# Projection stage of a metaformer layer: gate logits in two PSUM banks in turn, and each block's channel copy ahead of the next block's square root

## The chip, the cores and the metric

One NeuronCore of a Trainium2 chip runs the whole layer as one program. The metric is the device time of one execution in microseconds (us). Five engines work side by side, each through its own instruction stream in program order, and wait for each other by semaphores: PE (TensorE, matmuls; its weight loads are shown apart as PEld), DVE (VectorE), ACT (ScalarE), POOL (GpSimd) and SP (SyncE, which here issues DMAs).

## The reference

The input is 256 channels by 4096 tokens. Cut to what matters here:

```python
x = x + conv(_ln_c(x))            # 8 heads of attention over 4096 tokens, then the projection w_proj
t = tokens(x)                     # [4096, 256]
xf = layernorm(t)                 # mean and variance over the 256 channels
gate_logits = xf @ Wg + bg        # [4096, 8]
top_w, top_i = top_k(gate_logits, 2)
top_w = softmax(top_w)
out = t + sum over the 2 experts of  top_w * (gelu(xf @ W1[e] + b1[e]) @ W2[e] + b2[e])
```

## The kernel before

The program has three phases, one after the other: the queries, keys and values (`qkv_phase`), attention with all that stands between it and the experts (`back_phase`), and the experts (`expert_phase`). The change lies in the second phase, in the stage between the last attention head and the choice of experts. We call it the projection stage.

That stage goes through eight blocks of 512 tokens, b = 0 to 7 (`HEADS` in the code), each of four slices of 128 tokens (`TS`). A block passes through this chain:

1. PE `project(b)` (L943): eight matmuls with `w_proj` into `ps_x`, two banks for each of two buffers.
2. DVE `residual(b)` (L1058): adds the input block (L1064), then statistics per token: four `bn_stats` (L1069) and four `bn_aggr` into `moments` (L1075).
3. ACT `deviation(b)` (L1011): the square root of the variance, `std` (L1015).
4. DVE `normalize(b)` (L1078): a reciprocal (L1081) and four multiplications into `x_tok` (L1087). SP stores `x_tok` to memory.
5. PE `turn(b)` (L953): eight transposes (L959) of `x_tok` into `ps_t`, two banks, of which there is one set only.
6. ACT `channels(b)` (L1017): one copy of `ps_t` into `x_chan` (L1021), two buffers.
7. PE `gate(b)` (L963): eight matmuls (L969), each with eight output columns, of `x_chan` with `w_gate` into `ps_g`, which is bank 6.
8. DVE `add_bias(b)` (L1091): `ps_g` plus the bias into `logits` (L1093).

Beside this chain ACT and DVE split the first expert's weights into a high and a low part in four pieces, in blocks 3 to 6: ACT writes the high part (`split`, L1028 or L1031), then DVE the low part (L1101 or L1105). After block 7 DVE chooses the two best experts: `choose` (L1134) first for blocks 0 to 6 together (28 slices, from L1138 to L1150), and then, after `add_bias(7)`, for block 7. From there on it works out the table of slots with PE and ACT (L1185 to L1237), and the expert phase starts.

Nothing schedules this but the order in which the code is written, engine by engine. PE takes for b = 3 to 7 `project(b)`, `turn(b - 1)`, `gate(b - 2)`, and then

```python
            gate(HEADS - 2)
            turn(HEADS - 1)
            gate(HEADS - 1)
```

DVE takes `residual(b)`, `normalize(b)`, `add_bias(b - 2)`, a piece of the split, and at the end `add_bias(6)`, `choose` for blocks 0 to 6, `add_bias(7)`, `choose` for block 7. ACT takes `deviation(b)` and then `channels(b - 1)`. A gate waits for `chan_copied` and, as there is one bank for it, for `logits_ready` of the block before.

Bank 7, the second bank of the change, is `ps_den` in attention (L525). Its last reader is `norm` of the last head (L677), called as `last_norm()` on DVE just ahead of `add_bias(0)`; it counts `out_ready` up to `HEADS * SB`.

Of the kernel before, what the change touches and what calls it, by code (L numbers as in the profile page):

```python
# [15 lines left out]
HEADS = 8  # L16
D = C // HEADS
E = 8
# [3 lines left out]
P = 128  # L22
# [465 lines left out]
SB = HW // (QB * TB)  # L488
TS = TB // P
# [254 lines left out]
def back_phase(nc, x_rows, w_proj_t, Wg, bg, W1, b1, W2, b2, qk_dram, shift_dram, tok_dram, out_dram, v_sb, k_rows,  # L744
# [14 lines left out]
    with ExitStack() as ctx:  # L759
# [7 lines left out]
        psum = ps("psum", [P, 8, TB], F32)  # L767
        with ExitStack() as attention_only:
            sb_early, _, _ = allocators(nc, attention_only)
            probs = sb_early("probs", [P, 6, QB * TB], F32)  # L770
            group_sum = sb_early("group_sum", [P, 2, QB * TB], F32)
# [3 lines left out]
        x_chan = sb("x_chan", [P, 2, CC, TB], F32)  # L775
# [4 lines left out]
        logits = sb("logits", [P, NT, E], F32)  # L780
# [41 lines left out]
        w_proj, w_gate, b_gate, dump_zero = late.w_proj, late.w_gate, late.b_gate, late.dump_zero  # L822
# [3 lines left out]

        ps_x = psum[:, 0:4].rearrange("p (u a) t -> p u (a t)", u=2).rearrange("p u (s c) -> p u s c", s=TS)
        ps_t = psum[:, 4:6]
        ps_g = psum[:, 6, 0:TS * E].rearrange("p (s e) -> p s e", s=TS)
        ps_before = psum[:, 0, 0:NT * E].rearrange("p (n e) -> p n e", e=E)  # L830
        ps_total = psum[:, 1, 0:NT * E].rearrange("p (n e) -> p n e", e=E)
        ps_tab = psum[:, 2, 0:N_COLS]
# [23 lines left out]
        logits_ready = sem("logits_ready")  # L856
# [16 lines left out]
        attn_sync, attn_tensor, attn_scalar, attn_vector, scores_done, products_done, o_copied, out_ready = attention(  # L873
            nc, sem, psum, ident, ones, qk_dram, shift_dram, v_sb, k_rows, q_rows, probs, group_sum, out_raw, den_raw,
            rden, out_all, (consts_set, ident_set))
# [61 lines left out]
        @block.tensor  # L937
        def _(pe):
            last_denominators, last_turn_denominators, last_turn = attn_tensor(pe)
            pe.wait_ge(w_proj_loaded, DMA)  # L940
            pe.wait_ge(w_gate_loaded, 2 * DMA)

            def project(b):  # L943
                pe.wait_ge(out_ready, SB * (b + 1))
                if b >= 2:
                    pe.wait_ge(res_ready, b - 1)
                for s in range(TS):
                    for c in range(CC):
                        mm = nc.tensor.matmul(ps_x[:, b % 2, s], out_all[:, c, b, s], w_proj[:, c],
                                              start=c == 0, stop=c == CC - 1)  # L950
                mm.then_inc(sum_ready, 1)

            def turn(b):  # L953
                pe.wait_ge(tok_ready, b + 1)
                if b > 0:
                    pe.wait_ge(chan_copied, b)
                for s in range(TS):
                    for c in range(CC):
                        mm = nc.tensor.transpose(ps_t[:, c, s * P:(s + 1) * P], x_tok[:, b % 2, s, c * P:(c + 1) * P],  # L959
                                                 ident[:])  # L960
                mm.then_inc(chan_ready, 1)

            def gate(b):  # L963
                pe.wait_ge(chan_copied, b + 1)
                if b > 0:
                    pe.wait_ge(logits_ready, b)
                for s in range(TS):
                    for c in range(CC):
                        mm = nc.tensor.matmul(ps_g[:, s], x_chan[:, b % 2, c, s * P:(s + 1) * P], w_gate[:, c],  # L969
                                              start=c == 0, stop=c == CC - 1)  # L970
                mm.then_inc(gate_ready, 1)

            project(0)
            last_denominators()
            project(1)
            last_turn_denominators()
            turn(0)
            project(2)
            last_turn()
            turn(1)  # L980
            pe.wait_ge(o_copied, HEADS * SB)
            gate(0)
            for b in range(3, HEADS):
                project(b)
                turn(b - 1)
                gate(b - 2)
# [4 lines that stand above are left out]
            for part in range(2):  # L991
                tiles = slice(0, NT - TS) if part == 0 else slice(NT - TS, NT)
                pe.wait_ge(both_ready, part + 1)
                nc.tensor.matmul(ps_before[:, tiles], before[:], both[:, tiles], start=True, stop=True)
                nc.tensor.matmul(ps_total[:, tiles], ones_r[:], both[:, tiles], start=True, stop=True
                                 ).then_inc(sums_ready, 1)
            for i in range(NP2):
                if i % HOT == 0:
                    pe.wait_ge(hot_ready, i // HOT + 1)
                    pe.wait_ge(col_tok_ready, i // HOT + 1)  # L1000
                mm = nc.tensor.matmul(ps_tab[:], row_hot[:, i % RING], col_tok[:, i % RING], start=i == 0,
                                      stop=i == NP2 - 1)
                if i % HOT == HOT - 1:
                    mm.then_inc(hot_used, 1)

        @block.scalar
        def _(act):
            attn_scalar(act)
            act.wait_ge(eps_set, 1)

            def deviation(b):  # L1011
                act.wait_ge(moments_ready, b + 1)
                if b > 0:
                    act.wait_ge(rstd_ready, b)
                nc.scalar.activation(std[:], moments[:, :, 1:2], ACT.Sqrt, bias=eps_t[:]).then_inc(std_ready, 1)  # L1015

            def channels(b):  # L1017
                act.wait_ge(chan_ready, b + 1)
                if b >= 2:
                    act.wait_ge(gate_ready, b - 1)  # L1020
                nc.scalar.activation(x_chan[:, b % 2], ps_t[:], ACT.Copy).then_inc(chan_copied, 1)  # L1021

            def split(piece):
                if piece == 0:
                    act.wait_ge(weights_loaded, 2 * DMA)
                n = piece % 2
                if piece < 2:
                    nc.scalar.activation(w1_first[:, HIGH, n], w1_raw[:, n], ACT.Copy).then_inc(weights_high, 1)  # L1028
                else:
                    rows = slice(n * HJ // 2, (n + 1) * HJ // 2)  # L1030
                    nc.scalar.activation(w2_first[:, HIGH, rows], w2_raw[:, rows], ACT.Copy).then_inc(weights_high, 1)  # L1031

            deviation(0)
            for b in range(1, HEADS):
                deviation(b)
                channels(b - 1)
                if 3 <= b < 7:
                    split(b - 3)
            channels(HEADS - 1)
            act.wait_ge(gap_ready, 1)  # L1040
            nc.scalar.activation(e_gap[:], gap[:], ACT.Exp).then_inc(e_gap_ready, 1)
            for piece in range(NP2 // HOT):
                act.wait_ge(col_ready, piece + 1)
                if piece >= PIECES:
                    act.wait_ge(hot_used, piece - PIECES + 1)
                for i in range(piece * HOT + 1, (piece + 1) * HOT):
                    last = nc.scalar.activation(col_tok[:, i % RING], col_hot[:, i % RING], ACT.Copy,
                                                scale=tok_f[:, i // NT, i % NT:i % NT + 1])
                last.then_inc(col_tok_ready, 1)

        @block.vector
        def _(dve):
# [37 lines left out]

            def add_bias(b):  # L1091
                dve.wait_ge(gate_ready, b + 1)
                nc.vector.tensor_tensor(logits[:, b * TS:(b + 1) * TS], ps_g[:],  # L1093
                                        b_gate[:].rearrange("p (s e) -> p s e", s=1).to_broadcast([P, TS, E]),
                                        ALU.add).then_inc(logits_ready, 1)

# [62 lines left out]
            normalize(2)  # L1159
            last_norm()  # L1160
            add_bias(0)
            for b in range(3, HEADS):
                residual(b)
                normalize(b)
                add_bias(b - 2)
                if 3 <= b < 7:
                    split(b - 3)
                if b == 4:
                    constants()
            add_bias(HEADS - 2)  # L1170
            dve.wait_ge(logits_ready, HEADS - 1)
            choose(slice(0, NT - TS))
# [436 lines left out]
```

## Time and profile before

| what | value |
|---|---|
| median of 3 runs | 1812.67 us (1812.36 to 1813.53) |
| the profiled execution | 1813.2 us, of which its instructions span 1811.4 us |
| PE busy | 1745.8 us, 96% of the span |
| DVE busy | 1466.9 us, 81% |
| ACT busy | 1340.4 us, 74% |
| mean granted TensorE clock | 0.977 |
| projection stage and choice, from the first residual to the last choice | 1256.4 to 1320.3 us of the span |

The busy shares are means over stages with different limits, and they say little about this change: the stage in question is some 64 us of 1811. All times below are microseconds from the start of the span of the profiled execution.

### The profile page before, as it was taken

Reading aid. Unit: us, or ns where it says so; the run is one execution under the profiler, and the core shown is the slowest. Engines: PE = TensorE matmul, PEld = TensorE weight load, DVE = VectorE, ACT = ScalarE, POOL = GpSimd, SP = SyncE. Lnnn points to the kernel's source line nnn. Section 1 sums busy time; section 2 is a strip of 40 time slices with the busy share of each in tenths; the row PEclk is TensorE's granted clock in tenths of the full one; section 3 lists DMA queues with packets and bytes.
Section 4 is the critical chain, followed back from the end, with each engine's and each line's share of the span. In section 5 each row is a group of like instructions: output and inputs, shape, how many; then the busy total and the mean of one; then the engine's idle time right before and its main releaser. Section 6 shows DMA issues by size and latency. Waiting matters only on the chain. (4 is left out here: it accounts for less than half of the span.)

```text
span 1811.4 us, 30489 instructions
## 1 busy us (share of the span) xinstructions
PE 1745.8 (96%) x11438; PEld 1079.2 (60%) x11439; DVE 1466.9 (81%) x1315; ACT 1340.4 (74%) x1808; POOL 238.1 (13%) x242
## 2 busy tenths in 40 slices
PE   8978999999999999999999999999869999999997
PEld 6863444444444444444444444444859999999997
DVE  6877999999999999999999999999865555555543
ACT  4547889888888888888888898886246655555543
POOL 3000000000000000000000000000004544445544
PEclk9999999999999999999999999999959999999999
DMA  3663002002002002002002002003514433344223
GB/s 110 209 211 90 6 1 65 6 1 65 6 1 62 10 1 60 12 1 57 14 1 56 15 1 83 1 1 100 180 29 112 94 65 76 80 93 93 44 44 41
DMA packets 59742, 99.56 MB, mean 55 GB/s; under 512 B 11061, under 2 KB 41525, under 8 KB 58165
## 3 DMA queue, kind: packets, MB, share of 16 engines
q1 hardware_dynamic: 45244, 78.21, 14.8%
q0 software_dynamic: 14400, 20.01, 7.0%
q8 instruction: 65, 1.06, 0.3%
q14 instruction: 33, 0.27, 0.1%
HBM read 59.75 MB, written 35.29 MB: 52 GB/s over the span
## 5 line engine op out<-in xcount | busy, mean ns | idle before, releaser
L663 ACT ACTIVATE probs<-psum 128x1024 f32<-128x1024 f32 x1024 | 967.7, 1036 | 129.6 <-PE psum L571 121.3
L698 DVE TENSOR_TENSOR group_sum<-group_sum,probs 128x2048 f32<-128x2048 f32 x416 | 953.4, 2292 | 41.9 <-ACT probs L663 1.9
L571 PE MATMUL psum<-q_rows,k_rows 128*128 128x512 f32 x2048 | 594.6, 418 | 11.1 <-POOL ident L923 10.9
L571 PEld LDWEIGHTS psum<-q_rows,k_rows 128*128 128x128 f32 x2048 | 350.9, 189 | 372.0 <-ACT probs L663 302.9
L583 PE MATMUL psum<-probs,v_tokens 128*32 128x512 f32 x4096 | 513.1, 601 | 0.0
L1468 ACT ACTIVATE h_raw<-ps_h,b_cur 128x256 f32<-128x256 f32 x296 | 122.3, 464 | 173.3 <-PE ps_h L1416 173.3
L583 PEld LDWEIGHTS psum<-probs,v_tokens 128*32 128x32 f32 x4096 | 99.0, 109 | 222.8 <-issue 169.2
L1519 DVE TENSOR_TENSOR h_parts<-h_raw,h_parts 128x512 fp32r<-128x512 f32 x148 | 102.5, 692 | 130.4 <-ACT h_parts L1473 130.3
L1370 POOL DMA_INDIRECT out<-y,s_cols x74 | 120.8, 1633 | 63.2 <-DVE y L1534 39.6
L926 POOL MEMSET dump_zero<- 128x512 f32 x1 | 0.5, 530 | 970.2 <-PE psum L571 970.2
L1416 PE MATMUL ps_h<-xt_parts,w_first 128*128 128x256 f32 x960 | 120.3, 285 | 2.0 <-DVE xt_parts L1506 1.6
L1416 PEld LDWEIGHTS ps_h<-xt_parts,w_first 128*128 128x128 f32 x960 | 117.9, 191 | 2.7 <-issue 2.6
L1428 PE MATMUL ps_y<-w_first,h_parts 128*128 128x256 f32 x960 | 118.0, 282 | 0.0
L1428 PEld LDWEIGHTS ps_y<-w_first,h_parts 128*128 128x128 f32 x960 | 114.4, 188 | 0.0
L698 DVE TENSOR_TENSOR group_sum<-probs 128x2048 f32<-128x2048 f32 x48 | 109.7, 2285 | 5.6 <-ACT probs L663 5.6
L1416 PE MATMUL ps_h<-xt_parts,w_parts 128*128 128x256 f32 x816 | 100.7, 282 | 0.0
L1428 PE MATMUL ps_y<-w_parts,h_parts 128*128 128x256 f32 x816 | 100.6, 283 | 0.0
L1473 ACT ACTIVATE h_parts<-h_raw 128x512 fp32r<-128x512 f32 x148 | 93.6, 632 | 7.6
L1416 PEld LDWEIGHTS ps_h<-xt_parts,w_parts 128*128 128x128 f32 x816 | 99.0, 189 | 0.0
L1428 PEld LDWEIGHTS ps_y<-w_parts,h_parts 128*128 128x128 f32 x816 | 97.5, 189 | 0.0
L1530 DVE TENSOR_TENSOR y_bias<-ps_y,b_all 128x512 f32<-128x512 f32 x37 | 25.5, 690 | 82.2 <-PE ps_y L1428 82.2
L1348 POOL DMA_INDIRECT x_slots<-tok,g_cols x74 | 75.8, 1024 | 42.2 <-POOL g_cols L1356 30.6
(174 smaller groups left out, 1037.6 us busy)
## 6 DMA issues: line engine op xcount, KB each, us to landing
qk_parts<-parts SPq DMA_DIRECT2D x32, 512.0 KB, 3.7
w_raw<-W SPq DMA_DIRECT2D x16, 1024.0 KB, 5.8
k_rows<-qk_parts SPq DMA_DIRECT2D x21, 512.0 KB
q_rows<-qk_parts SPq DMA_DIRECT2D x7, 1024.0 KB
x_blk<-x SPq DMA_DIRECT2D x8, 512.0 KB, 3.7
x_blk<-x_rows SPq DMA_DIRECT2D x8, 512.0 KB, 5.5
out<-x_res SPq DMA_DIRECT2D x8, 512.0 KB, 3.3
tok<-x_tok SPq DMA_DIRECT2D x8, 512.0 KB, 3.7
```

The costliest lines, as they stand in the source:

```text
L571: mm = nc.tensor.matmul(ps_s[:, unit % NS, j * TB:(j + 1) * TB], k_rows[:, h % 2, kt * P:(kt + 1) * P], q_rows[:, h % 2, q0:q0 + TB], star ...
L583: mm = nc.tensor.matmul(ps_o[j * D:(j + 1) * D, :], v_sb[:, kt, h * D:(h + 1) * D], probs[:, m % NP, j * TB:(j + 1) * TB], start=kt == 0, ...
L663: nc.scalar.activation(probs[:, m % NP, half * HQ:(half + 1) * HQ], ps_s[:, unit % NS], ACT.Exp).then_inc(exp_done, 1)
L698: nc.vector.tensor_tensor(group_sum[:, (NG * n + g) % 2], first, probs[:, m % NP], ALU.add).then_inc(add_done, 1)
L1348: nc.gpsimd.indirect_dma_start(out=x_slots[:, c], out_offset=None, in_=tok_dram[:, :], in_offset=bass.IndirectOffsetOnAxis(ap=columns[:, c ...
L1370: nc.gpsimd.indirect_dma_start(out=acc_dram[:, :], out_offset=bass.IndirectOffsetOnAxis(ap=s_cols[:, c:c + 1], axis=0), in_=y[:, c], in_of ...
L1416: mm = nc.tensor.matmul(ps_h[:, jb, k], w1[u][:, a, c, j * P:(j + 1) * P], xt[:, b, c], start=n == 0, stop=n == CC * len(TERMS) - 1)
L1428: mm = nc.tensor.matmul(ps_y[:, s], h[:, a, j, s * P:(s + 1) * P], w2[u][:, b, j], start=j == 0 and n == 0 and s == 0, stop=j == HJ - 1 an ...
L1468: last = nc.scalar.activation(h_raw[:, jb % 2, k], ps_h[:, jb, k], ACT.Gelu, bias=b1_cur[:, u, j:j + 1])
L1473: nc.scalar.activation(h[:, HIGH, jb * PAIR:(jb + 1) * PAIR], h_raw[:, jb % 2], ACT.Copy).then_inc(h_high, 1)
L1519: nc.vector.tensor_tensor(h[:, LOW, jb * PAIR:(jb + 1) * PAIR], h_raw[:, jb % 2], h[:, HIGH, jb * PAIR:(jb + 1) * PAIR].bitcast(F32), ALU. ...
L1530: nc.vector.tensor_tensor(y_bias[:], ps_y[:], b2_all[:, bass.ds(e, 1)].to_broadcast([P, CH, C]), ALU.add).then_inc(bias_added, 1)
```

## The change

Three things are altered. `ps_g` becomes two banks, 6 and 7, and block b uses bank 6 + b % 2 in `gate` and in `add_bias`. The wait of `gate(b)` for the logits of block b - 1 becomes one for those of block b - 2; `gate(1)`, the first to write bank 7, waits for `out_ready` of the last head in its place. And on ACT `channels(b - 1)` now stands ahead of `deviation(b)` rather than behind it. No instruction is added or taken away.

```diff
-        ps_g = psum[:, 6, 0:TS * E].rearrange("p (s e) -> p s e", s=TS)
+        ps_g = psum[:, 6:8, 0:TS * E].rearrange("p u (s e) -> p u s e", s=TS)
...
             def gate(b):
                 pe.wait_ge(chan_copied, b + 1)
-                if b > 0:
-                    pe.wait_ge(logits_ready, b)
+                if b == 1:
+                    pe.wait_ge(out_ready, HEADS * SB)
+                if b > 1:
+                    pe.wait_ge(logits_ready, b - 1)
                 for s in range(TS):
                     for c in range(CC):
-                        mm = nc.tensor.matmul(ps_g[:, s], x_chan[:, b % 2, c, s * P:(s + 1) * P], w_gate[:, c],
+                        mm = nc.tensor.matmul(ps_g[:, b % 2, s], x_chan[:, b % 2, c, s * P:(s + 1) * P], w_gate[:, c],
...
             for b in range(1, HEADS):
+                channels(b - 1)
                 deviation(b)
-                channels(b - 1)
                 if 3 <= b < 7:
                     split(b - 3)
...
-                nc.vector.tensor_tensor(logits[:, b * TS:(b + 1) * TS], ps_g[:],
+                nc.vector.tensor_tensor(logits[:, b * TS:(b + 1) * TS], ps_g[:, b % 2],
```

ACT is the only engine on which instructions change places. In the listings `std` is the square root of `deviation`, `x_chan` the copy of `channels`, and `w_first` a piece of the weight split; the words in brackets are the semaphores for which the instruction waits. The start of the stage on ACT, blocks 0 to 2, before:

```order
L1015 ACT_TABLE_LOAD [waits moments_ready]
L1015 ACTIVATE std<-moments,eps_t 128x4 [waits eps_set]
L1015 ACTIVATE std<-moments,eps_t 128x4 [waits rstd3_ready,moments_ready]
L1021 ACTIVATE x_chan<-psum 128x1024 [waits chan_ready]
L1015 ACTIVATE std<-moments,eps_t 128x4 [waits rstd3_ready,moments_ready]
L1021 ACTIVATE x_chan<-psum 128x1024 [waits chan_ready]
```

The same place of the changed kernel, whose lines are two higher:

```order
L1017 ACT_TABLE_LOAD [waits moments_ready]
L1017 ACTIVATE std<-moments,eps_t 128x4 [waits eps_set]
L1023 ACTIVATE x_chan<-psum 128x1024 [waits chan_ready]
L1017 ACTIVATE std<-moments,eps_t 128x4 [waits rstd3_ready,moments_ready]
L1023 ACTIVATE x_chan<-psum 128x1024 [waits chan_ready]
L1017 ACTIVATE std<-moments,eps_t 128x4 [waits rstd3_ready,moments_ready]
```

The copy of block 0 now stands between the roots of blocks 0 and 1, and so on; the table load stays where it was.

The end of the stage on ACT, from the root of block 6 to the load of the next table, before:

```order
L1015 ACTIVATE std<-moments,eps_t 128x4 [waits rstd3_ready,moments_ready]
L1021 ACTIVATE x_chan<-psum 128x1024 [waits gate_ready,chan_ready]
L1031 ACTIVATE w_first<-w_raw 128x1024
L1015 ACTIVATE std<-moments,eps_t 128x4 [waits rstd3_ready,moments_ready]
L1021 ACTIVATE x_chan<-psum 128x1024 [waits gate_ready,chan_ready] x2
L1041 ACT_TABLE_LOAD
```

And in the changed kernel, again from the root of block 6:

```order
L1017 ACTIVATE std<-moments,eps_t 128x4 [waits rstd3_ready,moments_ready]
L1033 ACTIVATE w_first<-w_raw 128x1024
L1023 ACTIVATE x_chan<-psum 128x1024 [waits gate_ready,chan_ready]
L1017 ACTIVATE std<-moments,eps_t 128x4 [waits rstd3_ready,moments_ready]
L1023 ACTIVATE x_chan<-psum 128x1024 [waits gate_ready,chan_ready]
L1043 ACT_TABLE_LOAD
```

The piece of the split comes right behind the root of its block, without a copy between them, and the copies of blocks 6 and 7, which stood together behind the last root, now stand one ahead of it and one behind.

## Rows read from the trace of the kernel before

**Rows 1.** Windows: PE, PEld, DVE, ACT, POOL busy (instructions), PEclk, DMA share, GB/s.

```profile
1274.90:1307.10 32.20, 27.36 (x184) 24.85 (x181) 29.02 (x89) 9.82 (x14) 0.00 (x0) 0.96 0.49 167
1307.10:1320.30 13.20, 9.56 (x43) 8.92 (x43) 7.43 (x28) 2.31 (x2) 0.00 (x0) 0.50 0.11 40
```

**Rows 2.** Waits, 1250 to 1320: who waited for whom, total, times, longest.

```profile
PEld psum L969 <- ACT x_chan L1021: 5.4, 2, 3.9
...
DVE w_first L1105 <- ACT w_first L1031: 0.3, 2, 0.2
```

**Rows 3.** Timeline, all engines, end of the stage: start, duration, what, [idle before].

```profile
1301.57 1.85 PE L969 MATMUL psum<-w_gate,x_chan 128*128 128x8 f32 x16
...
1305.09 0.30 ACT L1015 ACTIVATE std<-moments,eps_t 128x4 f32<-128x4 f32 x1 [4.28 <-DVE moments L1075]
1305.30 1.00 ACT L1021 ACTIVATE x_chan<-psum 128x1024 f32<-128x1024 f32 x1
...
1305.64 1.38 DVE L1087 TENSOR_SCALAR x_tok<-x_res,moments,rstd 128x256 f32<-128x256 f32 x4
1306.93 0.18 DVE L1093 TENSOR_TENSOR logits<-psum,b_gate 128x32 f32<-128x32 f32 x1
...
1307.26 3.56 PE L969 MATMUL psum<-w_gate,x_chan 128*128 128x8 f32 x16 [3.84 <-DVE logits L1093]
1310.46 1.76 PEld L959 LDWEIGHTS psum<-ident,x_tok 128*128 128x128 f32 x8
...
1310.86 0.19 DVE L1093 TENSOR_TENSOR logits<-psum,b_gate 128x32 f32<-128x32 f32 x1 [3.74 <-PE psum L969]
...
1312.65 1.02 ACT L1021 ACTIVATE x_chan<-psum 128x1024 f32<-128x1024 f32 x1 [6.36 <-PE psum L959]
...
1313.73 3.58 PE L969 MATMUL psum<-w_gate,x_chan 128*128 128x8 f32 x16 [1.11 <-ACT x_chan L1021]
...
1315.75 0.39 DVE L1150 TENSOR_TENSOR both<-mask 128x224 fp32r<-128x224 f32 x1
...
1317.35 0.19 DVE L1093 TENSOR_TENSOR logits<-psum,b_gate 128x32 f32<-128x32 f32 x1 [1.21 <-PE psum L969]
```

**Rows 4.** Timeline, all engines: turn 5, then a whole block (project 7 to residual 7).

```profile
1294.21 1.09 PE L959 MATMUL psum<-ident,x_tok 128*128 128x128 f32 x8 [1.06 <-DVE x_tok L1087]
...
1296.85 3.70 PE L949 MATMUL psum<-w_proj,out_all 128*128 128x256 f32 x16
...
1299.77 1.04 ACT L1031 ACTIVATE w_first<-w_raw 128x1024 fp32r<-128x1024 f32 x1
1300.50 0.18 DVE L1093 TENSOR_TENSOR logits<-psum,b_gate 128x32 f32<-128x32 f32 x1
...
1300.64 1.09 PE L959 MATMUL psum<-ident,x_tok 128*128 128x128 f32 x8
1300.84 1.23 DVE L1105 TENSOR_TENSOR w_first<-w_raw,w_first 128x1024 fp32r<-128x1024 f32 x1 [0.16 <-ACT w_first L1031]
...
1301.99 1.22 DVE L1064 TENSOR_TENSOR x_res<-psum,x_blk 128x1024 f32<-128x1024 f32 x1
```

**Rows 5.** Timeline, start of the stage: turn 1, root 2, last norm, residual 3, gate 1.

```profile
1268.52 1.04 PE L959 MATMUL psum<-ident,x_tok 128*128 128x128 f32 x8
...
1270.88 0.30 ACT L1015 ACTIVATE std<-moments,eps_t 128x4 f32<-128x4 f32 x1 [3.85 <-DVE moments L1075]
...
1272.72 0.68 DVE L680 TENSOR_TENSOR out_all<-psum,rden 128x512 f32<-128x512 f32 x1
...
1274.90 1.23 DVE L1064 TENSOR_TENSOR x_res<-psum,x_blk 128x1024 f32<-128x1024 f32 x1 [1.40 <-issue]
...
1275.51 1.85 PE L969 MATMUL psum<-w_gate,x_chan 128*128 128x8 f32 x16
```

**Rows 6.** A window of half a microsecond, columns as in the first group.

```profile
1304.50:1305.00 0.50, 0.00 (x0) 0.00 (x0) 0.47 (x5) 0.00 (x0) 0.00 (x0) 0.52 1.08 383
```

**Rows 7.** Timeline, the stage behind the choice: ACT waits for DVE.

```profile
1327.62 12.05 ACT L1047 ACTIVATE col_tok<-col_hot,tok_f 128x82 fp32r<-128x82 f32 x42 [7.03 <-DVE col_hot L1223]
```

## The prediction

> **What bounds the kernel now.** The busy shares of the whole span don't help, as the stage is a small part of it. I read the windows of the stage first, then the list of waits, then the timeline around the waits.
>
> The windows show two parts. From 1274.9 to 1307.1, where blocks 3 to 7 flow, DVE is busy 29.02 of 32.20 us and PE 27.36: DVE sets the pace, PE is close behind. From 1307.1 to 1320.3 nobody is busy (DVE 7.43, PE 9.56 of 13.20) and the TensorE clock stands at 0.50, the lower of its two levels, 1.2 GHz [rows 1]. So the end of the stage is a chain of waits at half clock.
>
> The list of waits names one link: the weight load of a gate waits 3.9 us for a copy on ACT [rows 2]. The timeline names the others and their order: the gate itself waits 3.84 us for a bias addition, and the next bias addition 3.74 us for that gate [rows 3]. gate(5) ends at 1301.57 + 1.85 = 1303.42. gate(6) is next on PE, but its copy starts only at 1305.30, behind the root of block 7 (1305.09), and add_bias(5) comes only at 1306.93, since DVE has it behind normalize(7). So gate(6) starts at 1307.26 and takes 3.56 us where gate(5) took 1.85. Queued behind it on PE are turn(7), whose x_tok was ready at 1305.64 + 1.38 = 1307.02, and gate(7). DVE waits for gate(6) until 1310.86, chooses for blocks 0 to 6 until 1315.75 + 0.39 = 1316.14, waits 1.21 us for gate(7) and does add_bias(7) at 1317.35. Behind that each engine waits for DVE's results: ACT stands idle 7.03 us until DVE's tables of slots begin [rows 7]. What add_bias(7) gains, I take the end of the program to gain.
>
> **The change part by part.**
>
> *Earlier weight split.* In blocks 3 to 6 the high part on ACT moves ahead of a 1.00 us copy. DVE's low part now waits 0.16 us for it [rows 4], four times (two on L1105 [rows 2], two on L1101 alike). add_bias(4) ends at 1300.68; where DVE doesn't wait, its next instruction starts 0.09 us before the end of the last (1306.93 against 1307.02 [rows 3]); so the split could start at 1300.59 rather than 1300.84, 0.25 us earlier. With the copy gone, ACT ends its piece some 1.0 us earlier, which covers that. Four times 0.25 is 1.0 us, at the least 4 x 0.16 = 0.64; I take 1.0, since every unforced pair on DVE overlaps like this. DVE sets the pace, so all of it counts: project(7) ends at 1300.55, and residual(7), at 1301.99 now, would still come behind it at 1301.0 [rows 4]. x_tok of block 7 is ready at 1306.0.
>
> *gate(6) into the gap.* turn(6) ends at 1300.64 + 1.09 = 1301.73 [rows 4]. ACT is free (its split piece ended at 1300.81 even before), so the copy, 1.00 us, is done at 1302.7. add_bias(4), which is now the one that gate(6) needs, is done at 1300.68. So gate(6) follows gate(5) at 1303.4 at the latest and ends at 1305.3 at full clock, before x_tok(7). At half clock from its first matmul it would take 3.56 us and end at 1307.0, 1.0 us late for turn(7): this is the lower bound. I take nothing for it, because the clock before fell only about a microsecond after gate(5).
>
> *turn(7), copy, gate(7).* They now hang on x_tok(7) at 1306.0. From the first weight load of turn(7) to its copy took 1312.65 - 1310.46 = 2.19 us, from the copy to gate(7) 1.08, from there to add_bias(7) 3.62, all at half clock [rows 3]. With 0.05 for the semaphore add_bias(7) comes at 1306.05 + 2.19 + 1.08 + 3.62 = 1312.95. Meanwhile DVE does add_bias(6) at about 1306.0 and the choice for blocks 0 to 6, which took 1316.14 - 1310.86 = 5.28 us, until 1311.3. So DVE waits about 1.6 us for gate(7), and add_bias(7) moves from 1317.35 to 1312.95: **4.4 us earlier**.
>
> At full clock turn(7) would take 1.09, the copy 1.08 and gate(7) 1.85 us: done at 1310.1. Then the choice ends last, and add_bias(7) comes at 1311.25, 6.1 us earlier. Which clock? After a project PE stood idle 1.06 us, and the turn behind it still took 1.09 us, the time at full clock [rows 4]. About 1.1 us after gate(5) the clock fell: 0.52 in 1304.5 to 1305.0 [rows 6], and the 0.96 over the whole 32.20 us [rows 1] leaves room for no other fall. What TensorE did before this fall was a turn and a gate with eight columns, then nothing. In the changed kernel it does a turn, two such gates, and nothing from 1305.3 to 1306.0. This is more like the case that fell, so I price turn(7) and gate(7) at half clock.
>
> *The moved wait of ACT.* channels(b - 1) now stands ahead of deviation(b) and holds it, and the weight split behind it, until turn(b - 1) is done; DVE's normalize waits for the root. The tightest place is block 2: turn(1) ends at 1269.56, its copy at 1270.6, the root starts at 1270.88 now [rows 5]. 0.3 us are left, and were the root late, DVE's idle 1.40 us before residual(3) would cover it. At the other end turn(6) allows a copy done by 1302.7 against a root at 1305.09 [rows 3, 4]. Cost: nothing.
>
> *gate(1)'s new wait.* last_norm ends at 1272.72 + 0.68 = 1273.40, gate(1) starts at 1275.51 [rows 5]. project(4) and turn(3) queue behind it on PE, and DVE's residual(4) waits for those; 2.1 us of slack cover it. Without them each microsecond would show on PE. SP's and POOL's queues are as before, and no DMA is added; the later stores only follow x_res and x_tok by up to 1.0 us earlier.
>
> The sum: 1813.2 - 4.4 = 1808.8 us for an execution like the profiled one. The median of the runs lies 0.5 us below that one, so I predict **1808.3 us**.
>
> **The rivals.**
>
> *The clock holds through the end.* For it: the idle stretch ahead of turn(7) shrinks from 3.84 us to about 0.7, and one of 1.06 us ahead of turn(5) passed at full clock [rows 3, 4]. Against it: the fall came in the early part of the long stretch, after the same kind of gate. It gives 6.1 us: 1806.6. By the Trainium skill (TensorE: Matmul & The Clock Gate, HAM oscillation) the clock goes back to its lower level because of long idle gaps in the matmul stream; by that rule, with the gap filled by gate(6), it would hold, and this would be the case. The trace agrees only in part: the fall at 1304.5 followed a gap of about 1.1 us.
>
> *Less at the front, or gate(6) late.* With 0.64 us from the split and gate(6) at half clock from the start, turn(7) starts 1.0 us later than the 1306.05 of the sum, by gate(6)'s end: 3.4 us, 1809.3.
>
> *The change doesn't do what it says.* If something else held gate(6) beyond 1307 (another reader of bank 7, or a copy behind a late split piece), the end would stay as it is and only the 0.64 to 1.0 us of the split remain: 1811.7 to 1812.0. Nothing in the rows holds it.
>
> *Slower: the root waits for the turn in each block.* The place is ACT between bn_aggr and DVE's reciprocal: if turn(b - 1) ended later than 1.0 us before the moments are ready, DVE would stall for the rest, in up to seven blocks. To end above 1816.3 (0.2% slower) the delays must eat the 4.4 us and add 3.6, 8.0 in all, or 1.1 us in each of seven blocks; in block 7 the copy is done 2.4 us ahead of need, so the turn would have to be 3.5 us late there. PE at half clock through all blocks could do that: then each turn lies behind a project and a gate of twice their time. The clock was at 0.96 in this part [rows 1], so it has a small chance. The Trainium skill (PSUM — Partial Sum Buffer, Engine vs sequencer instructions) says that ScalarE's queue is strictly first in, first out; by that rule a late turn really holds the root behind it, and this is the case it would make.
>
> **How the numbers follow.** Chances: half clock as forecast 55%, clock holds (or falls only in gate(7), about 5.4 us) 17%, less at the front or gate(6) late 13%, nothing gained at the end 8%, slower 7%. The range takes the first two whole and two thirds of the third, down to a gain of 2.8: 1806.3 to 1809.9. About 0.2%, 3.6 us, is what a measurement of this kernel can tell from no change; the forecast of 4.4 clears it by 0.8. Faster by over 0.2% are the whole second case, 50 of the 55 of the first and 3 of the 13 of the third: 70%. Within 0.2% are the rest of these (15) and the fourth case: 23%. Slower: 7%.
>
> **What would show it.** Right: gate(6) directly behind gate(5) with no wait for logits; the waits of L1101 and L1105 for ACT gone; residual(7) about 1.0 us earlier; turn(7) within 0.1 us of x_tok(7); choice and gate(7) side by side; a wait of 1 to 2 us left before add_bias(7), with gate(7) at some 3.6 us. Wrong: roots that start behind a copy later than their moments, DVE idle ahead of L1081 by more than 0.4 us, a gate(7) of 1.9 us (then the second number holds), or gains at add_bias(7) that the expert phase doesn't keep.

## The result, and the profile after

| | before | changed | ratio, 95% interval |
|---|---|---|---|
| first series | 1812.67 us (7 runs, 1810.48 to 1814.11) | 1806.93 us (7 runs, 1806.13 to 1808.59) | 0.9970, 0.9958 to 0.9981 |
| second series | 1813.36 us (19 runs, 1810.80 to 1814.90) | 1807.39 us (9 runs, 1806.47 to 1809.96) | 0.9975, 0.9965 to 0.9985 |

The change made the kernel faster, by 0.25 to 0.30%. 1808.3 was forecast, from 1806.3 to 1809.9.

The end of the projection stage in the changed kernel, all engines, answers to [rows 3, 4]; the lines of the code are two higher than before from `gate` on:

```profile
1298.44 1.22 DVE L1107 TENSOR_TENSOR w_first<-w_raw,w_first 128x1024 fp32r<-128x1024 f32 x1
...
1298.48 1.09 PE L959 MATMUL psum<-ident,x_tok 128*128 128x128 f32 x8
...
1299.41 3.64 PE L971 MATMUL psum<-w_gate,x_chan 128*128 128x8 f32 x32
1299.58 1.22 DVE L1066 TENSOR_TENSOR x_res<-psum,x_blk 128x1024 f32<-128x1024 f32 x1
1299.62 1.02 ACT L1023 ACTIVATE x_chan<-psum 128x1024 f32<-128x1024 f32 x1 [1.87 <-PE psum L959]
...
1302.68 0.30 ACT L1017 ACTIVATE std<-moments,eps_t 128x4 f32<-128x4 f32 x1 [2.04 <-DVE moments L1077]
...
1303.22 1.38 DVE L1089 TENSOR_SCALAR x_tok<-x_res,moments,rstd 128x256 f32<-128x256 f32 x4
1304.52 0.28 DVE L1095 TENSOR_TENSOR logits<-psum,b_gate 128x32 f32<-128x32 f32 x2
...
1304.66 1.97 PE L959 MATMUL psum<-ident,x_tok 128*128 128x128 f32 x8 [1.61 <-DVE x_tok L1089]
...
1306.66 1.02 ACT L1023 ACTIVATE x_chan<-psum 128x1024 f32<-128x1024 f32 x1 [3.69 <-PE psum L959]
...
1307.74 3.58 PE L971 MATMUL psum<-w_gate,x_chan 128*128 128x8 f32 x16 [1.11 <-ACT x_chan L1023]
...
1309.49 0.39 DVE L1152 TENSOR_TENSOR both<-mask 128x224 fp32r<-128x224 f32 x1
...
1311.36 0.19 DVE L1095 TENSOR_TENSOR logits<-psum,b_gate 128x32 f32<-128x32 f32 x1 [1.48 <-PE psum L971]
```

gate(5) and gate(6) are now one row of 32 records (each of a gate's eight matmuls shows as two) in 3.64 us, both at full clock and without a wait between them, where gate(6) alone took 3.56 before. add_bias(5) and add_bias(6) stand in one row too (1304.52). turn(7) begins 0.06 us after the last part of x_tok (1303.22 + 1.38 = 1304.60), and gate(7) runs beside the choice, which ends at 1309.49 + 0.39 = 1309.88. What is left of the chain of waits is 1.48 us ahead of add_bias(7).

The waits of the stage after (who waited for whom, total, times, longest):

```profile
ACT std L1017 <- DVE moments L1077: 10.5, 7, 2.8
...
PEld psum L971 <- ACT x_chan L1023: 1.5, 1, 1.5
DVE logits L1095 <- PE psum L971: 1.5, 1, 1.5
```

The two waits of DVE's split for ACT are gone from the list, and the one wait of a gate's weight load for a copy is that of gate(7). Every root (seven after block 0) still waits for DVE's moments and none for a copy: the moved wait costs nothing.

The clock, in windows with columns as in [rows 1]; the first two answer to [rows 6], the third to the second of [rows 1]:

```profile
1304.00:1304.50 0.50, 0.00 (x0) 0.00 (x0) 0.50 (x2) 0.00 (x0) 0.00 (x0) 1.00 0.00 0
1304.50:1305.00 0.50, 0.34 (x2) 0.34 (x3) 0.47 (x4) 0.00 (x0) 0.00 (x0) 0.61 0.00 0
1307.10:1320.30 13.20, 4.79 (x20) 4.41 (x20) 10.39 (x46) 2.10 (x3) 0.00 (x0) 0.50 0.15 3
```

It fell at about 1304.6, some 1.5 us after the end of gate(6) (1299.41 + 3.64 = 1303.05) and as turn(7) began, so turn(7) took 1.97 us and gate(7) 3.58.

**Three parts of the time.** The start of the span to residual(0), the stage from there to add_bias(7), and the rest are told apart below for all profiles, in us; each number is a difference of two starts in that profile.

| profile | ahead of the stage | the stage | behind it | residual(0) to residual(7) |
|---|---|---|---|---|
| before | 1256.43 | 60.92 | 494.05 | 45.56 |
| changed | 1255.03 | 56.33 | 493.74 | 44.55 |
| changed, again | 1254.60 | 56.31 | 494.69 | 44.53 |
| e1, order alone | 1256.24 | 59.89 | 494.97 | 44.54 |
| e2, banks alone | 1254.92 | 60.05 | 494.43 | 45.58 |
| e3, wide fillers | 1254.17 | 54.77 | 495.26 | 44.54 |
| e4, narrow fillers | 1254.99 | 56.56 | 494.25 | 44.55 |
| e5, root held | 1256.91 | 58.54 | 495.05 | 46.74 |
| e6, halves | 1256.78 | 55.16 | 494.66 | 44.53 |
| e7, halves and fillers | 1255.35 | 57.19 | 494.96 | 45.39 |
| e8, the same again | 1256.04 | 54.80 | 495.66 | 44.56 |
| e9, halves again | 1253.58 | 55.19 | 494.33 | 44.56 |

The profiled executions differ by 6.3 us of span (1811.4 to 1805.1). 4.59 of them lie in the stage. 1.40 lie ahead of it, where the two kernels are the same, and 0.31 behind it. The stage repeats to 0.03 us when a kernel is profiled twice (changed, and halves) unless the clock falls elsewhere; the time ahead of it moved by 3.2 us between two profiles of one kernel (e6 and e9). So the stage is what the experiments below are read by.

### The profile page after: what moved, and what is told of

The parts are those of the page before. It is cut to its first block and busy times, and to the rows that moved or that the text cites. A ratio compares the mean times of both kernels' runs of the same rounds, so it can differ in the third digit from the quotient of the medians.

```text
span 1805.1 us, 30489 instructions
## 1 busy us (share of the span) xinstructions
PE 1743.5 (97%) x11438; PEld 1076.7 (60%) x11439; DVE 1466.4 (81%) x1315; ACT 1341.2 (74%) x1808; POOL 239.9 (13%) x242
```

## The experiments

My theory was that of the prediction: the two parts of the change matter only together, since gate(6) is held by the late copy and by the late bias addition; and what is left is bounded by turn(7), copy and gate(7) at half clock. Rivals: one part does it all; the clock falls because of idle time; DVE's choice ends last anyway; the order on ACT has a price.

**The change again.**

> The changed kernel again, unaltered, beside the others of this series. My theory says that what the change moves is only the stretch from residual(0) to add_bias(7), 56.33 us in its first profile against 60.92 before, and that the time ahead of residual(0) (1254.2 to 1256.4 us in six profiles) and behind add_bias(7) (493.7 to 495.3) changes from run to run by itself: the stage 56.3 again, the other two anywhere in these limits, 1806 to 1809 us. Rival, that the change also makes the parts ahead of the stage and behind it shorter: 1255.0 and 493.7 again.

Measured: 56.31 us for the stage; 1254.60 ahead of it and 494.69 behind, the latter 0.64 more than in the profile of before, so it is not shown to get shorter by the change. Ahead of the stage the profiles of the changed kernel and of the runs made from it lie between 1253.58 and 1256.91, on both sides of the 1256.43 of before. That the change moves this part is not shown; of the kernel before there is one profile only.

**e1, the order on ACT alone**, on the kernel before:

```diff
             for b in range(1, HEADS):
+                channels(b - 1)
                 deviation(b)
-                channels(b - 1)
```

> One part alone: the channel copy ahead of the next root, but one bank and the old wait of each gate for the logits of the block before. All times here are counted from the start of residual(0) to add_bias(7): 60.92 us before, 56.33 with the whole change. My theory, that the two parts open the same place only together: the copy of block 6 is early, but gate(6) still waits for add_bias(5), so it comes right behind that at half clock; only the 1.0 us of the weight split is gained: 59.9 us, some 1.0 us (0.06%) less time than before. Rival, that the order on ACT is the change and the second bank adds nothing: 56.3 us, 4.6 us less.

Measured: 59.89 us; 1811.10 us against 1812.12 (ratio 0.9995, 0.9986 to 1.0004). The end of its stage:

```profile
1300.82 1.02 ACT L1021 ACTIVATE x_chan<-psum 128x1024 f32<-128x1024 f32 x1 [1.87 <-PE psum L959]
...
1305.72 0.19 DVE L1093 TENSOR_TENSOR logits<-psum,b_gate 128x32 f32<-128x32 f32 x1
...
1306.05 3.55 PE L969 MATMUL psum<-w_gate,x_chan 128*128 128x8 f32 x16 [3.59 <-DVE logits L1093]
```

The copy of block 6 is done at 1301.84, and still gate(6) stands until add_bias(5). The gain of 1.03 us is that of the split: the last column of the table has it before residual(7) already (44.54 against 45.56).

**e2, the two banks alone**, on the changed kernel with the old order on ACT:

```diff
             for b in range(1, HEADS):
-                channels(b - 1)
                 deviation(b)
+                channels(b - 1)
```

> The other part alone: two banks in turn and the wait for the logits of two blocks ago, but each copy behind the next block's root. My theory: gate(6) waits for the copy of block 6, which stands behind the root of block 7 and ends at 49.9 us of the stage; gate(6) starts 0.9 us earlier than before, still at half clock, the split gains nothing: 60.0 us from residual(0) to add_bias(7), 0.9 us less time than before. Rival, that the second bank is the change: 57.3 us (all but the split's 1.0).

Measured: 60.05 us; 1811.21 against 1812.12 us (0.9991, 0.9982 to 1.0000). Here the copy is what gate(6) waits for:

```profile
1303.60 0.30 ACT L1017 ACTIVATE std<-moments,eps_t 128x4 f32<-128x4 f32 x1 [4.28 <-DVE moments L1077]
1303.81 1.00 ACT L1023 ACTIVATE x_chan<-psum 128x1024 f32<-128x1024 f32 x1
...
1304.86 3.58 PE L971 MATMUL psum<-w_gate,x_chan 128*128 128x8 f32 x16 [2.93 <-ACT x_chan L1023]
```

Alone the parts gain 1.03 and 0.87 us, 1.90 together; in one kernel they gain 4.59. Both rivals, of one part that does it all, fall: 2.7 us come only when both waits are gone, because then gate(6) moves into PE's gap ahead of x_tok(7).

**e3 and e4, fillers in PE's idle places.** e3 on the changed kernel:

```diff
+            def fill(n):
+                for _ in range(n):
+                    nc.tensor.matmul(psum[:, 1, 0:C], out_all[:, 0, 0, 0], w_proj[:, 0], start=True, stop=True)
+
+            pe.wait_ge(res_ready, HEADS - 1)
+            fill(2)
             gate(HEADS - 2)
+            fill(1)
             turn(HEADS - 1)
+            fill(2)
             gate(HEADS - 1)
```

e4 has `psum[:, 1, 0:E]` and `w_gate[:, 0]` in the filler, and twice as many.

> The whole change, and PE has matmuls of 256 columns without use in its last idle places: two between gate(5) and gate(6), one behind gate(6), two between turn(7) and gate(7), each some 0.46 us at full clock. They write a bank that nobody reads. My theory, that the price of the end is the half clock of turn(7) and gate(7) and that the clock fell because of what PE did there, narrow gates and then nothing: the clock holds, turn(7) takes 1.1 and gate(7) 1.9 us, DVE's choice for blocks 0 to 6 ends last, and add_bias(7) comes 54.8 us after residual(0), 1.5 us less than with the whole change; 1805.4 us. If the clock falls all the same, the two fillers ahead of gate(7) take 1.85 us in a gap of 1.1: 57.1 us, 0.8 us more.

> As the run with wide fillers, but each filler of 256 columns is replaced by two of 8 columns, which take the same time of PE (about 0.23 us each at full clock). Rival of the clock, that it falls because PE stands idle: with the idle places filled it holds here as well, 54.8 us from residual(0) to add_bias(7). My theory, that narrow matmuls don't keep it up: it falls as in the whole change, turn(7) takes 2.0 us, gate(7) 3.6, and the four fillers ahead of gate(7) take 1.85 us in a gap of 1.1: 57.1 us, 0.8 us more than the whole change.

Measured: e3 54.77 us of stage, 1806.79 against 1812.12 us (0.9972, 0.9960 to 0.9984); e4 56.56, 1807.67 us (0.9977, 0.9967 to 0.9987). The windows of e3, then of e4 with its turn(7) and gate(7), columns as in [rows 1]:

```profile
1303.00:1304.00 1.00, 1.00 (x4) 0.49 (x4) 0.96 (x6) 0.00 (x0) 0.00 (x0) 0.52 0.00 0
1306.50:1307.00 0.50, 0.50 (x4) 0.25 (x3) 0.45 (x2) 0.48 (x2) 0.00 (x0) 1.00 0.00 0
```

```profile
1302.00:1304.30 2.30, 2.30 (x22) 2.26 (x21) 1.87 (x10) 0.30 (x1) 0.00 (x0) 1.00 0.52 184
1304.30:1305.00 0.70, 0.44 (x3) 0.38 (x3) 0.67 (x4) 0.00 (x0) 0.00 (x0) 0.74 0.00 0
1305.00:1306.00 1.00, 1.00 (x7) 1.00 (x6) 0.93 (x3) 0.00 (x0) 0.00 (x0) 0.50 0.51 183
...
1304.62 1.97 PE L959 MATMUL psum<-ident,x_tok 128*128 128x128 f32 x8 [0.26 <-DVE x_tok L1097]
...
1307.95 3.56 PE L971 MATMUL psum<-w_gate,x_chan 128*128 128x8 f32 x16
```

e3 gave the time that I expected, but not in the way that I expected. My theory there, that wide fillers hold the clock, missed: it did fall, at about 1303.0, though the rows show PE busy without a gap, and turn(7) took 1.97 us. It was back by 1306.5, so gate(7) took 1.95:

```profile
1303.80 1.97 PE L959 MATMUL psum<-ident,x_tok 128*128 128x128 f32 x8
...
1306.88 1.86 PEld L971 LDWEIGHTS psum<-w_gate,x_chan 128*128 128x128 f32 x16 [0.25 <-ACT x_chan L1031]
...
1308.94 0.18 DVE L1103 TENSOR_TENSOR logits<-psum,b_gate 128x32 f32<-128x32 f32 x1
```

With gate(7) at full clock add_bias(7) waits for nothing, DVE's choice ends last, and the stage takes 1.56 us less than in the changed kernel and 6.15 less than before: the price of the half clock in the prediction (6.1 against 4.4, or 1.7) was about right. In e4 PE was busy in 2.30 of 2.30 us with gates and their like, then idle for 0.26 us, and the clock fell at 1304.6 all the same; gate(7) took 3.56. So the fall needs no long idle stretch, and in e3 it had none at all. What the width of the matmuls does is not shown: the clock fell behind wide fillers as well as behind narrow ones, and one profile of each can't tell whether the wide ones brought it back. e4 lost 0.23 us to the changed kernel, and not 0.8: from the start of its four fillers ahead of gate(7) to that gate went 1.57 us (1306.38 to 1307.95) rather than 1.85, and the first of them started 0.2 us before the recorded end of turn(7).

**e5, the root held.**

```diff
+        held = sem("held")
...
                 channels(b - 1)
+                act.wait_ge(chan_copied, b)
+                for k in range(2):
+                    if b > 1 or k > 0:
+                        act.wait_ge(held, 2 * (b - 1) + k)
+                    nc.scalar.activation(row_hot[:, 0:HOT].rearrange("p i n -> p (i n)"),
+                                         x_chan[:, (b - 1) % 2].rearrange("p c t -> p (c t)"), ACT.Copy
+                                         ).then_inc(held, 1)
                 deviation(b)
```

> The whole change, and ACT makes two more copies of 1.0 us without use between each channel copy and the next root, in all seven blocks (2.3 us with their waits), so that each root really waits behind the copy. The idle time of ACT ahead of the roots in the changed kernel was 0.81, 0.26, 1.27, 1.34, 2.75, 2.05 and 2.04 us for blocks 1 to 7: with that cover gone, my theory has block 1 late by 1.5 us, block 2 by 2.0 of which DVE's 1.39 us of waiting for project(3) takes most, blocks 3 and 4 by 0.8 and 0.3, the others by 0.2 at most: 60.0 us from residual(0) to add_bias(7), 3.7 us more than the whole change, with DVE waiting ahead of its reciprocal in blocks 1 to 4 only. If the root doesn't hang on the order at all: 56.3. If each copy counted in full: 72.

Measured: 58.54 us, 2.21 more than the changed kernel; 1811.72 against 1813.36 us (0.9991, 0.9982 to 1.0000). DVE's reciprocals of blocks 1 to 4, with the wait for the root in brackets (0.36 where the root is on time):

```profile
1267.90 0.18 DVE L1091 RECIPROCAL rstd<-std 128x4 f32<-128x4 f32 x1 [1.62 <-ACT std L1018]
...
1274.76 0.18 DVE L1091 RECIPROCAL rstd<-std 128x4 f32<-128x4 f32 x1 [2.18 <-ACT std L1018]
...
1280.96 0.18 DVE L1091 RECIPROCAL rstd<-std 128x4 f32<-128x4 f32 x1 [0.92 <-ACT std L1018]
...
1287.17 0.18 DVE L1091 RECIPROCAL rstd<-std 128x4 f32<-128x4 f32 x1 [0.39 <-ACT std L1018]
```

Less 0.36 these are 1.26, 1.82, 0.56 and 0.03. Of block 2's 1.82 DVE's 1.39 us before residual(3) took most, as foreseen: 1.26 + 0.43 + 0.56 + 0.03 = 2.28, against 2.21 measured. The slower rival is a real mechanism, and the cover that I named is what hides it; my 3.7 was too much, as the two copies with their waits took 2.15 us rather than 2.3, block 1 was late by 1.26 rather than 1.5, and blocks 4 to 7 by 0.03 at most, where I had 0.3 and up to 0.2.

**e6, block 7 in two halves.** In `turn(7)` and `gate(7)` and the copy between them, cut to the core (the first half's four transposes go to banks 4 and 5 as before, the second half's to the free banks 0 and 1):

```diff
+            for half in range(2):
+                for s in range(2 * half, 2 * half + 2):
+                    for c in range(CC):
+                        mm = nc.tensor.transpose(psum[:, 4 - 4 * half + c, s * P:(s + 1) * P],
+                                                 x_tok[:, 1, s, c * P:(c + 1) * P], ident[:])
+                mm.then_inc(chan_ready, 1)
...
+            for half in range(2):
+                act.wait_ge(chan_ready, HEADS + half)
+                tokens = slice(half * TB // 2, (half + 1) * TB // 2)
+                nc.scalar.activation(x_chan[:, 1, :, tokens], psum[:, 4 - 4 * half:6 - 4 * half, tokens], ACT.Copy
+                                     ).then_inc(chan_copied, 1)
```

> The whole change, and block 7 goes through turn, copy and gate in two halves of 256 tokens, the second half through two free banks, so that the copies run beside PE. My theory, that at the end turn(7), the copy and gate(7) at half clock are the chain that ends last, 6.7 us against 5.3 of choice: the copy's 1.08 us leaves the chain, PE goes from turn to gate without a gap, add_bias(7) comes at 55.3 us of the stage, 1.1 less than with the whole change, and DVE's wait there shrinks from 1.48 to about 0.4. Rival, that DVE's choice ends last anyway: 56.3.

Measured: 55.16 us; 1807.30 against 1813.36 us (0.9965, 0.9951 to 0.9978). From its timeline:

```profile
1306.39 1.97 PE L996 MATMUL psum<-ident,x_tok 128*128 128x128 f32 x8 [1.61 <-DVE x_tok L1109]
1307.60 0.60 ACT L1060 ACTIVATE x_chan<-psum 128x512 f32<-128x512 f32 x1 [2.89 <-PE psum L996]
...
1308.34 3.56 PE L1004 MATMUL psum<-w_gate,x_chan 128*128 128x8 f32 x16
1308.39 0.60 ACT L1060 ACTIVATE x_chan<-psum 128x512 f32<-128x512 f32 x1 [0.20 <-PE psum L996]
...
1311.94 0.19 DVE L1115 TENSOR_TENSOR logits<-psum,b_gate 128x32 f32<-128x32 f32 x1 [0.32 <-PE psum L1004]
```

PE goes from turn to gate without a gap, still at half clock, and DVE waits 0.32 us rather than 1.48. This shows that turn, copy and gate were what ended last.

**e7 and e8, halves and wide fillers** (two ahead of gate(6), one behind it), and the same kernel once more:

> The halves, and the wide matmuls without use two ahead of gate(6) and one behind it. Whether the clock holds or not in gate(7), DVE's choice should end last or nearly so: 54.8 us from residual(0) to add_bias(7), the least that this order of DVE's work allows; if the clock is low from turn(7) on, 55.3.

> The halves with the wide matmuls once more, unaltered. In the first profile of this kernel the stage took 57.19 us and not 54.8, because the clock went to its lower level during project(7), three microseconds before the first of the added matmuls: there project took 5.2 us and DVE waited 0.76 for it. My theory, that this fall is a matter of the single execution and not of the edit: without it the stage takes 54.8 to 55.3 us. Rival, that the added matmuls bring it about: 57.2 again.

Measured: e7 57.19 us, e8 54.80; 1806.12 against 1813.36 us (0.9963, 0.9949 to 0.9977) and 1807.55 against 1813.10 (0.9964, 0.9951 to 0.9978). In e7, which missed both of its expected times, the clock fell in the middle of the stage (a window, then gate(4), project(7) and DVE's residual(7)):

```profile
1295.00:1296.00 1.00, 1.00 (x6) 0.91 (x6) 1.00 (x4) 0.00 (x0) 0.00 (x0) 0.56 0.15 43
...
1293.56 2.01 PE L971 MATMUL psum<-w_gate,x_chan 128*128 128x8 f32 x16
1295.42 5.23 PE L949 MATMUL psum<-w_proj,out_all 128*128 128x256 f32 x16
...
1300.74 1.22 DVE L1093 TENSOR_TENSOR x_res<-psum,x_blk 128x1024 f32<-128x1024 f32 x1 [0.76 <-issue]
```

gate(4) took 2.01 us instead of 1.85: the clock fell at about 1295.1, in its last matmuls and not yet in project(7), again with PE busy. It was back at 1298.5. PE was late from there on, and turn(7) began 1.27 us after x_tok(7) was ready (1305.78, 1307.05). The first filler comes only behind gate(5), at 1303.06, some 8 us after the fall (and not the three of the expectation for e8), so the fall is not its doing, and e8, the same program, does not have it. In e8 the clock held until about 1308.8, 0.4 us before the end of gate(7), which the whole change never showed:

```profile
1305.00:1308.50 3.50, 2.88 (x22) 2.27 (x22) 3.26 (x11) 2.04 (x3) 0.00 (x0) 1.00 0.42 150
...
1308.00:1309.00 1.00, 1.00 (x10) 1.00 (x10) 0.93 (x3) 0.83 (x1) 0.00 (x0) 0.92 0.01 1
...
1305.69 1.09 PE L1003 MATMUL psum<-ident,x_tok 128*128 128x128 f32 x8 [0.22 <-DVE x_tok L1116]
1307.18 2.04 PE L1011 MATMUL psum<-w_gate,x_chan 128*128 128x8 f32 x16 [0.40 <-ACT x_chan L1067]
```

**e9, the halves again.**

> The halves alone once more, as the version with the shortest end that needs no matmuls without use: 55.2 us from residual(0) to add_bias(7) as in its first profile, 1.1 us less than with the whole change, if the clock holds until gate(6) is done. In time that is 0.06%, less than one series can tell from the whole change: some 6 us or 0.3% less than before.

Measured: 55.19 us; 1806.27 against 1813.10 us (0.9964, 0.9950 to 0.9977). The halves are a version that beats both kernels in the stage, by 1.1 to 1.2 us over the whole change; in time the two can't be told apart by these runs.

## Why the prediction was right, and where it was off

**The weight split** was to give 1.0 us: residual(7) comes 1.01 us earlier in the stage, and e1 alone gives the same 1.02.

**gate(6)** was to run behind gate(5) at full clock and end before x_tok(7): it did. It ended earlier than I had it, 1.6 us ahead of turn(7) and not 0.7, because I let gate(5) stand where it was although turn(6) hangs on DVE and moved with it. This had no price, as turn(7) waits for x_tok(7) anyway.

**turn(7), copy and gate(7)** were the term that was mis-sized: 2.19 us from the first weight load of turn(7) to its copy was taken from a place where that load had gone ahead under the gate [rows 3]. With nothing ahead of it the step took 1306.66 - 1304.66 = 2.00. This 0.19 is the difference between the 4.4 us forecast and the 4.59 measured in the stage.

**The clock** was low for turn(7) and gate(7) as priced. So it was in all five profiles that have both parts of the change and no fillers (changed, changed again, e5, e6, e9), but why is not shown. My ground was that what PE did was more like the case that fell, eight-column gates and then nothing; e3 fell without the pause and behind wide fillers, and two profiles of one kernel had the fall in different places (e7 at 1295.1, e8 at 1308.8). The forecast had the right state of the clock by likeness, not by a known cause. The Trainium skill (TensorE: Matmul & The Clock Gate, HAM oscillation) puts the fall down to long idle gaps; e4 fell after a gap of 0.26 us, and e3 at 1303.0 without one. The measurement decides: a long gap is not needed, and the rival that rested on that rule had the right price (6.1 us; e3 gained 6.15) for a condition that did not bring it about in e3 and e4.

**The moved wait of ACT** cost nothing, and e5 shows why: the cover is 0.8, 0.3 and 1.3 us in the first blocks, and it turns into DVE's wait when it is used up. By the Trainium skill (PSUM — Partial Sum Buffer, Engine vs sequencer instructions) ScalarE's queue is strictly first in, first out. The runs agree: in e5 the root of block 2 came only behind the held copies, and DVE waited 2.18 us for it.

**The end** was to keep what add_bias(7) gained. It did as far as can be seen: ACT's tables of slots [rows 7] begin 71.19 us after residual(0) before (1327.62) and 66.59 us after it in the changed kernel (1321.62), 4.60 us sooner, and behind add_bias(7) the profiles have 493.7 to 495.7 us, in no order with the edits. The median fell by 5.7 and 6.0 us in the two series, 1.2 to 1.4 more than the stage; the intervals (a gain of 0.19 to 0.42% and 0.15 to 0.35%) hold 4.6 us, and I have no run that shows another gain. In the other runs the gain of the median differs from that of the stage by up to 0.8 us one way and 1.1 the other (in e7, whose one profile has the early fall, by 3.5), so the surplus may be scatter; it stays open. That the first profile of the changed kernel ended 6.3 us earlier is the stage, 1.4 us of the part ahead of it, where the two kernels are the same, and 0.3 behind it.

## What to carry to other kernels

When an instruction waits for two things that are late by about the same, removing either one shows almost nothing; count what it would start on if both were gone, and in which state of the engine, before judging either. Read a small change from the stretch that it touches, from one fixed start to another, when the rest of the program moves by more than the gain. And where an in-order engine is given an earlier wait, work out the idle time ahead of each instruction behind it: that is the price at which the move begins to cost.

## What the runs showed of the hardware

The clock fell from its upper to its lower level with the rows showing TensorE busy all the time: in e3 at 1303.0, in e7 at 1295.1 and in e8 at 1308.8; in e4 at 1304.6, after a gap of 0.26 us. Gates of eight columns ran in the microseconds ahead of each of these falls; that they bring it about is not shown. The halved clock shows in both kinds of work: a gate of 1.85 us took 3.56, project 5.23 instead of 3.70 with part of it at half clock (e7). And one program's time ahead of the stage moved by 3.2 us between two profiles (1256.78 and 1253.58), more than the 2.8 us that the change was predicted to gain at the least within its range.
